# Two-layer cross attention: where the softmax denominators of the last score group are added

**Profiler page.** How to read it: one execution, slowest core, us unless ns; L and a number is a source line. 1 busy time by engine, 2 the same in 40 slices (tenths; PEclk the granted TensorE clock), 3 DMA queues, 4 the chain that set the end, 5 groups by cost and what they waited for, 6 DMA issues and landing times.

```text
span 1484.6 us, 42586 instructions
## 1 busy us (share of the span) xinstructions
PE 1418.8 (96%) x18048; PEld 1132.1 (76%) x18048; DVE 880.3 (59%) x2292; ACT 588.2 (40%) x1194; POOL 678.1 (46%) x662
## 2 busy tenths in 40 slices
PE   5998999999999999999999999999999999999897
PEld 3777777877887778877888778887788777887775
DVE  5156536686366654667546773567636676457673
ACT  2234423453344433445234443344434443344343
POOL 0325224662356533564345633466334563256575
PEclk9999999999999999999999999999999999999999
DMA  9654432344514553236623466133441445221420
GB/s 348 212 191 174 173 126 84 122 157 149 182 64 150 172 196 126 84 131 216 215 79 115 136 202 237 57 123 128 168 151 64 147 140 197 77 64 58 138 67 28
DMA packets 117289, 209.66 MB, mean 141 GB/s; under 512 B 9724, under 2 KB 90492, under 8 KB 116508
## 3 DMA queue, kind: packets, MB, share of 16 engines
q1 hardware_dynamic: 116988, 206.60, 40.5%
q10 hardware_dynamic: 112, 0.34, 0.1%
HBM read 153.96 MB, written 76.57 MB: 155 GB/s over the span
## 4 chain that ended last, share of the span: by engine, by line
PE 81%; DVE 10%; DMA 4%; issue 3%; ACT 1%; POOL 0%; POOLq 0%; SPq 0%; ACTq 0%; DVEq 0%
PE sc_ps L747 19%; PE job_ps L670 18%; PE job_ps L683 17%; PE pv_ps L768 10%; PE max_ps L707 9%; DVE max_ps L989 5%; PE job_ps L783 4%; PE job_ps L795 2%; PE job_ps L813 2%; DVE recip L1010 2%; DMA max_keys<-mask_rows 1%; DVE xt_lo L976 1%; DMA wk_lo<-weights 1%; DVE chunk_max L989 1%; DMA weights<-in_Wk0T_dram 1%
## 5 line engine op out<-in xcount | busy, mean ns | idle before, releaser
L989 DVE CUSTOM_DVE_ANT_0 max_ps<-max_ps,bias_row 112x500 f32<-112x500 f32 x768 | 507.3, 701 | 302.1 <-PE max_ps L707 301.4
L1212 POOL TENSOR_TENSOR acc<-acc,probs 125x448 f32<-125x448 f32 x384 | 444.9, 1181 | 225.8 <-ACT probs L948 225.8
L948 ACT ACTIVATE probs<-sc_ps 125x448 f32<-125x448 f32 x768 | 380.6, 542 | 412.4 <-PE sc_ps L747 276.8
L1212 POOL TENSOR_TENSOR acc<-probs 125x448 f32<-125x448 f32 x128 | 144.7, 1151 | 374.0 <-ACT probs L948 374.0
L747 PE MATMUL sc_ps<-max_rows,max_keys 64*125 64x224 f32 x1536 | 226.8, 270 | 12.1 <-DVE max_rows L1001 9.4
L768 PE MATMUL pv_ps<-probs,vals 125*32 125x112 f32 x6144 | 206.0, 265 | 0.6 <-ACT probs L948 0.5
L747 PEld LDWEIGHTS sc_ps<-max_rows,max_keys 64*125 64x125 f32 x1536 | 171.3, 186 | 17.8 <-DVE max_rows L1001 10.2
L683 PE MATMUL job_ps<-wv_hi,xt_hi 128*125 128x512 f32 x384 | 159.0, 414 | 9.8 <-ACT vals L900 7.6
L768 PEld LDWEIGHTS pv_ps<-probs,vals 125*32 125x32 f32 x6144 | 139.4, 110 | 32.3 <-issue 1.0
L670 PE MATMUL job_ps<-xt_hi,wk_hi 128*128 128x500 f32 x384 | 156.8, 408 | 3.1 <-DVE xt_lo L976 3.1
L683 PE MATMUL job_ps<-wv_lo,xt_hi 128*125 128x512 f32 x384 | 152.1, 396 | 0.0
(11 more groups left out here) (92 smaller groups left out, 2271.4 us busy)
## 6 DMA issues: line engine op xcount, KB each, us to landing
vals<-in_ctx_dram SPq DMA_DIRECT2D x32, 750.0 KB
context_turned<-in_ctxT_dram SPq DMA_DIRECT2D x7, 3000.0 KB, 18.5
mem_hi<-context_hi SPq DMA_DIRECT2D x28, 750.0 KB, 6.8
xt_lo<-context_turned SPq DMA_DIRECT2D x21, 1000.0 KB, 5.2
context_hi<-xt_hi SPq DMA_DIRECT2D x21, 1000.0 KB, 4.6
context_lo<-xt_lo SPq DMA_DIRECT2D x21, 1000.0 KB, 7.5
mem_lo<-context_lo SPq DMA_DIRECT2D x27, 750.0 KB, 4.4
wo<-in_Wo0T_dram SPq DMA_DIRECT2D x8, 1024.0 KB, 9.7
```

The costliest lines, as they stand in the source:

```text
L948: nc.scalar.activation(tile_of(n).rearrange("p j c -> p (j c)"), sc_ps[n % SC][0:TP, 0:W], ACT.Exp).then_inc(s_exp, 1)
L989: nc.vector.tensor_tensor_reduce(out=bank, in0=bank, in1=bias_row[:, layer, c * CW:(c + 1) * CW], scale=1.0, scalar=FLOOR, op0=ALU.add, op ...
L1212: nc.gpsimd.tensor_tensor(acc[0:TP, h, :], first, probs[0:TP, n % RING * W:(n % RING + 1) * W], ALU.add).then_inc(s_acc, 1)
```

**Starting point.**

- median of 3 runs: 1485.8 us (1484.96 to 1489.54)
- the profiled execution, its own time: 1486.5 us
- its span in the profile: 1484.6 us
- TensorE matmuls busy: 1418.8 us, 96% of the span
- VectorE busy: 880.3 us, 59%
- POOL busy: 678.1 us, 46%
- ScalarE busy: 588.2 us, 40%
- POOL adds `acc<-acc,probs`: 384, 444.9 us, mean 1181 ns
- POOL adds `acc<-probs` (two tiles of a unit's first two groups): 128, 144.7 us, mean 1151 ns
- chain that ended last: PE 81%, DVE 10%, DMA 4%, issue 3%
- the sum's matmuls (L783) in that chain: 4%

**Computes.**

```python
# layer 0
Q = (x @ Wq.T + bq).reshape(B, L, NH, HD)
K = (ctx @ Wk.T + bk).reshape(B, Vn, NH, HD)
V = (ctx @ Wv.T + bv).reshape(B, Vn, NH, HD)
scores = einsum('blhd,bvhd->bhlv', Q, K) / sqrt(HD), masked with -inf
attn = softmax(scores, axis=-1)
out = einsum('bhlv,bvhd->blhd', attn, V).reshape(B, L, H) @ Wo.T + bo
x = layer_norm(x + out) * ln_g + ln_b
# layer 1
Q = (layer_norm(x) * gamma + beta) @ Wq.T, then the same attention with K = V = ctx
x = x + attn @ Wout.T
```

**Patch.**

`TAIL` is the number of last groups of a unit whose probability tiles TensorE multiplies by ones itself. It goes from 1 to 0. POOL then adds ten times a unit instead of eight, the add that is put off into the next unit is that of group 5 in place of group 4, and the sum multiplies only the two accumulators, 16 matmuls in place of 32. ScalarE's exponential of group 1 waits for the POOL add that reads its ring slot, in place of the sum.

```diff
-TAIL = 1
+TAIL = 0
...
                             elif g == 0:
                                 act.wait_ge(s_acc, (u - 1) * N_ACC + acc_count(G - 2, h))
                             else:
-                                act.wait_ge(s_job, banks.done(("sum", u - 1)))
+                                act.wait_ge(s_acc, (u - 1) * N_ACC + acc_count(G - 1, h))
```

**Estimate beforehand.** TensorE was taken to bound the kernel, with matmuls busy for 96% of the span. Terms: -19 + 24 + 2 = +7 us, lowered to +4 us for absorbed delay, giving 1490 us, range 1478 to 1500 us.

**Effect.** The kernel now needs 1.5% more time.

The kernel takes 1508.97 us (median of 4 runs, 1505.76 to 1512.60); the kernel before, run beside it, takes 1487.32 us (1484.96 to 1489.54). The ratio is 1.0149, 95% interval 1.0126 to 1.0173: 21.6 us slower. The profiled execution has a span of 1506.8 us against 1484.6 us.

The account below looks back on a forecast made before the run.

Parts of the forecast that it names:

- the sum's gain: At the sum, 16 of 32 matmuls go: at most 25 us, counted as about 0.3 us a unit, 19 us.
- where TensorE stalls: At the first R of some 20 of 64 units, those without a projection in group 5: R waits 1.2 us for `blk_hi`.
- the stalls, the end and what is absorbed: Waits at R 24 us, last sum's wait for two more adds 2 us; a little absorbed where TensorE would await VectorE.
- that this is all that the stalls cost: At R, stalls were priced at 20 x 1.2 = 24 us, with no term for slower matmuls behind them.

**Why the prediction was wrong.**

The measured time is 21.6 us above that of before and was forecast as 4 us above. The main cause: POOL's two adds more a unit make its queue too long at a unit's end, and TensorE, which bounds the kernel, stands still in 18 units more (26.1 us of new waits for `blk_hi`, the masked queries that its first "R" needs) and runs slower behind the stalls. The shorter sum gives back 19.3 us, less than half of what this costs. The steps, one by one:

- **Right: the sum's gain.** It was put at 19 us, below the 25 us that the 16 matmuls occupy, because VectorE's reductions follow closely in a unit's first group. With the sum cut to the two accumulators and eight adds kept (the last group is then missing in the denominators) the kernel took 1467.4 us against 1486.7 us, 19.3 us less. Where VectorE has the low half of a key to make ahead of the reductions a unit gains only 0.1 us, in the others up to 0.4.
- **Right: where TensorE stalls.** Two more adds in POOL's queue were to delay `blk_hi` past the first R in some 20 units with no projection behind group 5, and to be harmless in the others. There are 21 such units, and the trace shows new waits at R in 18 of them and in no other; in the units with a projection, ten adds with the old sum left the length at 17.51 us, as before.
- **Nearly right: the stalls, the end and what is absorbed.** Stalls were forecast at 24 us (20 of 1.2 us), the end at 2 us, and 3 us were taken off because TensorE would have waited for VectorE anyway: 23 us. With ten adds on POOL and the old sum of 32 matmuls (the last group counts twice in the denominators) the trace has 25.9 us of new waits for `blk_hi`, 3.1 us more of waits at sums of the last unit, and 6.2 us less in six waits for VectorE's row maxima (1.03 us each before, none now): 22.8 us. That this sum fits so well is in part luck, as the single stalls run from 0.8 to 1.9 us; in the longest POOL's adds and `blk_hi` meet VectorE's subtractions (`blk_hi` 0.99 us in place of 0.56).
- **Wrong: that this is all that the stalls cost.** The prediction priced a stall at its own length and put at nothing what comes behind it. With ten adds and the old sum the kernel took 1529.2 us against 1486.7 us, 42.5 us more in place of 23. In the profiled pair (44.6 us) TensorE is idle for 30.7 us more and busy for 13.9 us more with the same 18048 matmuls. So the terms left out are slower matmuls, 13.9 us, longer waits for the mask rows, 8.3 us, and a longer wait for VectorE in one early unit, 1.7 us. Some smaller waits became shorter, by 2 us.

What these terms are, by the traces:

- TensorE's clock. With the change it was 1.2 GHz for 69 us in place of 30 us (from the mean granted clock, 0.977 and 0.990); with ten adds and the old sum for 61 us. In equal units with the same wait of 1.8 us at R, the length was 17.05 us where the clock stayed at 2.4 GHz, 17.59 and 17.69 us where it fell behind the wait, and 18.62 us where it stayed down longer. With ten adds and the old sum such units took 17.45 us, and 18.11 and 18.82 us with a fall; in the kernel before, with no wait at R, 16.49 us and 18.04 us. So a fall costs a unit 0.5 to 1.6 us. Falls come with stalls: between 200 us and the last unit the kernel before had 9 stalls of over 0.8 us and 3 falls, the changed kernel 24 and 9, and each fall began during such a stall or within 2.1 us behind it. For the extra 31 us at half the clock that is at most 15.5 us. The Trainium skill (TensorE: Matmul & The Clock Gate, Terms) puts the penalty at the throttled time times one minus the clock ratio: for the 39 us more of the change an estimate of 20 us. The unit of 18.04 us, in which TensorE was busy throughout the fall, bears out such a loss (1.55 us more); those of 17.59 and 17.69 us lost about a third as much, so 20 us is an upper end here.
- The restart behind a stall. In equal units with a wait of 1.40 us at R and the clock at 2.4 GHz throughout, ten adds with the old sum made the unit 1.84 us longer (22.92 in place of 21.08): R starts 1.56 us later, and the matmuls from R to the end of the sum take 0.28 us more.
- The mask rows. The wait for them grew from 2.6 us to 8.0 us with the change and to 10.9 us with ten adds and the old sum. In the one that ends at 699.8 us the load was issued 6.3 us before its use in place of 4.3 us and still came later; the large store of context_lo had been issued 1.4 us ahead of it, and at the same moment before. That the store held it up is argued from these times and not shown. The wait is 3.8 and 5.0 us in the two kernels without stalls, so the stalls are not its only cause.
- The end. The last sum waits 2.97 us in place of 0.80 us for POOL, as forecast (2 us); another wait of 0.96 us stands at the sum just before it.

No run held the clock, so how the 13.9 us of busy time divide between clock and restarts is not shown. That the stalls as a whole are the cause is shown from two sides. With the change kept out of the 21 units that have no projection behind group 5, the kernel took 1476.6 us, 10.6 us faster than before, though POOL still did 86 of its 128 more adds. And with `blk_hi` put ahead of the late adds the stalls moved to the sum (27.9 us of waits for the last add) and the kernel stayed slow, 1515.6 us: POOL's time is short at that place, whatever it does first.

A later sum, meant to give POOL's adds that time, is no way out: with the sum behind the second R in the kernel before, and nothing else changed, the kernel took 1520.5 us, 33.8 us more, because the sum had filled TensorE's wait for VectorE's reductions.

**What to carry to other kernels.**

A helper engine that is busy for 46% of the time can still have no room at the one place where the bottleneck engine waits for it: look at its queue in the stretch before each hand-over, kind of unit by kind of unit, and make the change only in the kinds that have the room. Price a new stall of TensorE in three parts: its length, less the waits behind it that it swallows (6.2 us of 25.9 here), plus what the matmuls behind it lose by restart and clock (13.9 us here). Work that looks like pure cost may be filling a wait; measure what moving it costs before using the move as a test.

**What the runs showed of the hardware.**

- Stalls of TensorE of 1 to 2 us go with falls of its granted clock from 2.4 to 1.2 GHz: mean 0.990 before, 0.977 with 19 waits at R, 0.972 with 20 waits at the sum, and 0.987 and 0.985 in the two kernels that kept the change's gain without its stalls. Between 200 us and the last unit there were 3 falls before, 9 with the 19 waits at R (8 with the old sum), 12 with the 20 waits at the sum, and 3 and 4 in the two kernels without such stalls. In that part the eight kernels have 132 stalls of TensorE of over 0.8 us and 52 falls; each of the falls began during such a stall or within 2.6 us behind it, whatever TensorE had waited for (POOL, VectorE or a load), and well over half of the stalls had none.
- A fall of the clock cost equal units between 0.5 and 1.6 us: most where TensorE was busy throughout the fall (18.04 against 16.49 us), least behind a stall at R (17.59 against 17.05 us). What makes the difference is not shown.
- VectorE's subtractions of the context pieces (two inputs, 128x500) took 866 ns on average before and 1028 ns with the change, but 868 ns with the same ten adds in the order that puts `blk_hi` first. POOL and VectorE delay each other only where they meet: two adds 2.66 us in place of 2.23, two subtractions 2.71 us.
